# One-hots of the source keys for three strips per VectorE operation instead of two

**Profiler page.** One profiled execution on the slowest core, in us unless ns is written; L12 is line 12 of the kernel. 1 busy time (PEld: TensorE's weight loads), 2 busy tenths in 40 slices (PEclk: granted clock), 3 DMA queues, 4 the chain that ended last, 5 costly groups with the idle time before them and its releaser, 6 DMA issues.

```text
span 632.5 us, 13074 instructions
## 1 busy us (share of the span) xinstructions
PE 594.6 (94%) x5565; PEld 368.8 (58%) x5565; DVE 330.2 (52%) x688; ACT 252.7 (40%) x552; POOL 64.8 (10%) x68
## 2 busy tenths in 40 slices
PE   6789798989999989999999999999999999999996
PEld 5677687755566644744447644448544458444456
DVE  6999989979999946612214521116411118201124
ACT  0378967757666615502114311116111117011223
POOL 5650115411100000000000000000000000000004
PEclk9899999999999999999999999999999999999999
DMA  4990000000000000100000100000100000100024
GB/s 149 326 298 7 3 4 29 7 5 5 5 5 1 6 4 3 34 1 1 1 1 2 34 1 1 1 1 2 35 1 1 1 1 1 34 2 1 1 60 145
DMA packets 13321, 19.23 MB, mean 30 GB/s; under 512 B 2263, under 2 KB 7397, under 8 KB 13251
## 3 DMA queue, kind: packets, MB, share of 16 engines
q1 hardware_dynamic: 12099, 16.00, 8.3%
q0 software_dynamic: 1152, 2.20, 1.4%
HBM read 16.26 MB, written 1.60 MB: 28 GB/s over the span
## 4 chain that ended last, share of the span: by engine, by line
PE 57%; DMA 1%; DVE 1%; POOL 1%; ACT 1%; issue 0%; POOLq 0%; SPq 0%; DVEq 0%
PE bank L1399 41%; PE bank L1460 7%; PE bank L1435 6%; PE bank L1430 2%; DMA h_pieces<-x 1%; POOL h_pieces L1591 1%; DVE bn_stats L1615 1%; ACT h L1533 1%; PE bank L257 0%; DVE bn_small L1621 0%; PE bank L283 0%; ACT bn_small L1529 0%; POOLq L1354 0%; SPq L1373 0%; DVE bn_small L1626 0%
## 5 line engine op out<-in xcount | busy, mean ns | idle before, releaser
L1399 PE MATMUL bank<-adj,h_pieces 128*128 128x504 bf16 (+1 forms) x1372 | 263.5, 351 | 0.0
L1399 PEld LDWEIGHTS bank<-adj,h_pieces 128*128 128x128 f16 x1372 | 123.0, 97 | 141.4 <-issue 10.2
L1615 DVE BATCH_NORM_STATS2 bn_stats<-bank 128x6 f32<-128x504 f32 (+1 forms) x70 | 42.7, 627 | 221.1 <-PE bank L1435 220.6
L1002 ACT ACTIVATE adj<-bank 128x450 bf16<-128x450 f32 x175 | 95.0, 549 | 56.8 <-PE bank L860 53.6
L1514 ACT ACTIVATE h<-bank 128x504 f32<-128x504 f32 (+1 forms) x28 | 15.2, 544 | 226.5 <-PE bank L1399 226.5
L488 DVE TENSOR_TENSOR h<-iota_lo,h 128x1536 bf16<-128x1536 bf16 (+2 forms) x95 | 86.8, 914 | 10.0 <-PE bank L860 7.7
L494 PE MATMUL bank<-adj,h_pieces 128*128 128x450 bf16 x343 | 82.6, 352 | 1.1 <-POOL adj L625 1.1
L883 PE MATMUL bank<-h,adj 128*17 128x40 f32 (+11 forms) x1752 | 75.8, 202 | 7.7 <-DVE h L669 5.5
L852 PE MATMUL bank<-h 128*128 128x75 bf16 x1064 | 68.1, 199 | 15.7 <-DVE h L488 14.4
L852 PEld LDWEIGHTS bank<-h 128*128 128x128 bf16 x1064 | 55.0, 98 | 44.5 <-DVE h L488 22.9
L883 PEld LDWEIGHTS bank<-h,adj 128*17 128x17 f32 x1752 | 65.7, 101 | 12.7 <-DVE h L669 10.3
(11 more groups left out here) (163 smaller groups left out, 383.2 us busy)
## 6 DMA issues: line engine op xcount, KB each, us to landing
adj<-attr SPq DMA_DIRECT2D x1, 2524.5 KB
adj<-attr SPq DMA_DIRECT2D x1, 1963.5 KB, 14.7
weights<-wpack SPq DMA_DIRECT2D x5, 323.0 KB, 2.9
out<-h SPq DMA_DIRECT2D x6, 256.0 KB
adj<-attr SPq DMA_DIRECT2D x1, 1402.5 KB, 5.9
adj<-attr SPq DMA_DIRECT2D x2, 561.0 KB, 5.2
h<-mpack SPq DMA_DIRECT2D x5, 179.0 KB, 2.3
adj<-order SPq DMA_DIRECT2D x2, 202.0 KB, 2.5
```

The costliest lines, as they stand in the source:

```text
L1002: nc.scalar.activation(out_view(u), bank_view(n % CNT_BANKS), ACT.Copy).then_inc(s_ev, 1)
L1399: last = nc.tensor.matmul(agg_ps[b][:, 0:w], hp[:, k, s, :], adj[:, k, c * LW:c * LW + w], start=(k == 0 and s == 0), stop=stop and s == p ...
L1615: V.bn_stats(stats[:, h, ds(c * 6, 6)], w1_bank(c, h)).then_inc(st_done, 1)
```

**Old kernel.**

| | us |
|---|---|
| time, median of 3 | 633.62 |
| span of the profiled execution | 632.5 |
| PE busy | 594.6 (94%) |
| DVE busy | 330.2 (52%) |
| DVE busy of 16 us, 48 to 64 / 64 to 80 / 96 to 112 | 15.26 / 15.62 / 15.82 |
| PE busy of the same 16 us | 14.60 / 12.65 / 14.40 |
| DVE busy of 16 us, 144 to 160 / 176 to 192 / 208 to 224 | 14.04 / 14.70 / 13.90 |
| PE busy of the same 16 us | 14.74 / 15.10 / 14.97 |
| PE waited for the source one-hots, 16 to 116 us | 7.8 (10 times) |
| PE waited for the source one-hots, 116 to 222 us | 6.6 (7 times) |
| DVE waited for PE ahead of source one-hots, 116 to 222 us | 7.7 (9 times) |

**Computes.**

```python
h = relu(layernorm(x))                       # 3125 x 128
for l in range(5):
    agg_x = segment_sum(h[src], dst, n) + h
    agg_e = segment_sum(edge_attr @ EW[l].T + EB[l], dst, n) + EB[l]
    t = concat([agg_x, agg_e], 1) @ W1[l].T + B1[l]      # 3125 x 256
    t = relu(batch_norm(t) * BNW[l] + BNB[l])
    h = t @ W2[l].T + B2[l]                  # relu in all layers but the last
return x + h
```

**Patch.**

`PAIR` goes from 2 to 3, so each of the two VectorE operations writes three strips, 2304 and 1368 elements on each partition instead of 1536 and 912. There are still two slots, each larger: two new SBUF tensors hold half of them, the others lie in space of `h1`. The overflow batches move by at most two strips, to multiples of three. Some small scratch views of the first layer's weights move, and the buffer for dynamic DMA descriptors is set to 8192.

```diff
-PAIR = 2
-OV_AT = (56, 60, 74, 98, 124, 148, 170)
+PAIR = 3
+OV_AT = (57, 60, 75, 99, 126, 150, 171)
@@
+            lo_spare = sb(ctx, "lo_onehots", [P, PAIR * SG * P], BF16)
+            a_spare = sb(ctx, "a_onehots", [P, PAIR * SG * AP], BF16)
@@
-            lo_oh = [carve(PAIR * SG * P), h1[:, 1, LO_AT:LO_AT + PAIR * SG * P // 2].bitcast(BF16)]
-            a_oh = [carve(PAIR * SG * AP) for _ in range(SLOTS)]
+            lo_oh = [carve(PAIR * SG * P), lo_spare[:, :]]
+            a_oh = [h1[:, 1, LO_AT:LO_AT + PAIR * SG * AP // 2].bitcast(BF16), a_spare[:, :]]
@@
-            ab0, ub0 = a_oh[0][:, 0:8].bitcast(F32), a_oh[0][:, 8:12].bitcast(F32)
+            ab0, ub0 = (lo_oh[0][:, 4 * HID + 8 * D + a:4 * HID + 8 * D + b].bitcast(F32) for a, b in ((0, 8), (8, 12)))
@@
-            at = LO_AT + PAIR * SG * P // 2
+            at = LO_AT + PAIR * SG * AP // 2
@@
-    nc = bacc.Bacc("TRN2", target_bir_lowering=False, num_devices=1)
+    nc = bacc.Bacc("TRN2", target_bir_lowering=False, num_devices=1, dynamic_dma_scratch_size=8192)
```

**Estimate beforehand.** VectorE and TensorE were taken to wait for each other in turn, TensorE setting the pace after 68 strips. 633.6 + 4 (overflow batches) + 4 (target one-hots) - 1.7 (VectorE's saving) = 640 us, range 633.5 to 646.

**Effect.** Slower: a run takes 2.2% more time than it did.

The kernel with batches of three took 647.57 us (median of 5 runs, 647.17 to 650.07) against 633.62 us; the ratio is 1.0225 with a 95% interval of 1.0212 to 1.0239. That is 14 us slower. The direction was forecast, the size was not: 640 us and at most 646 us had been expected.

A forecast was written before the change was run, and what follows sets the result against it.

The forecast's parts named there:

- target one-hots: First 68 strips: third one waits for the batch's first step; 0.5 us for each of 22 batches, 4 us net of 11.
- early overflow batches: Two overflow batches in the first 68 strips: TensorE's stall 0.6 us longer at each, 1 us in all.
- The saving of VectorE: Fewer, longer one-hot operations: at most 9 us, counted 4.5 us, of which about 1.7 us in the first 68 strips.
- The late overflow batches: Five overflow batches after strip 68: both slots taken, TensorE's stall 0.6 us longer at each, 3 us in all.
- The way to the other side: Target one-hots don't bind, all 4.5 us saved count, overflow stalls partly caught up: 631 us; faster had chance 0.14.

**Why the prediction had the direction and missed the size.**

**What the time is made of.** The change is 14 us slower because a longer batch of source one-hots lengthens every point at which VectorE may start only on a report of TensorE, and TensorE soon has nothing to do until the batch is written. From the start of a batch on VectorE to TensorE's next counts it is now 2.20 us instead of 1.56. There are two such points. One is the overflow batch, which takes one of the only two slots: with a buffer of its own for it, the kernel with batches of three took 634.6 us instead of 647.6. The other is the one-hots of the edge targets, with two slots for three steps of a batch: a third slot alone gave 639.4 us, and VectorE's wait ahead of them fell from 10.8 to 1.4 us. Not all of these 13.0 and 8.1 us was added by the change, as both lags were there before, only shorter: the third slot also gives 3.0 us to two strips a batch. With both removed three strips a batch took 631.9 us and two strips a batch 631.6 us: the difference of 13.5 us was down to 0.2, give or take some 2. With the new buffers and the smaller descriptor buffer but two strips a batch, and the overflow batches at their old strips, the kernel took 634.1 us, so the buffers cost nothing. What the new places of the overflow batches cost by themselves no run shows.

**Where the forecast of 640 us fell short.** It added 6.3 us to the time before, and the strips of the profiled execution took 13.0 us more. The table spreads the 2.3 us that it gave to the first 68 strips (4 us for the target one-hots less 1.7 us saved) evenly over them; the rest are differences of the two traces, in us.

| stretch | forecast | measured | TensorE idle longer | TensorE busy longer |
|---|---|---|---|---|
| ahead of the first counts | 0 | 1.2 | 0.3 | 0.9 |
| to strip 46 | 1.6 | 3.9 | 1.8 | 2.1 |
| strips 46 to 68, with the two early overflow batches | 1.7 | 5.4 | 3.6 | 1.8 |
| from strip 68, with the five late ones | 3.0 | 2.5 | 3.1 | -0.6 |

The steps that failed are two terms. The price of the two early overflow batches was put too low, and that of a lower granted clock was put at nothing. The first batch, also put at nothing, adds 1.2 us.

**The saving of VectorE: right in size.** The prediction put it at 4.5 us of start-to-start time in all, next to nothing of it on the path after strip 68. In the trace after, a batch of three lasts 2.06 us from its start to the next operation's (118.31 to 120.37) and a batch of two lasted 1.42 us before (105.16 to 106.58): 0.07 us for each three strips, 4.1 us for 58 of them. With the overflow batches in a buffer of their own and a third target slot the strips from 68 on took 84.9 us with three a batch and 85.9 us with two, so the saving is worth about 1 us there. The Trainium skill (VectorE: DVE Perf Modes, in the section on the TRN2 errata) says that operations reading SBUF pay a fixed cost for each instruction; by that rule, the trace agrees, with about 0.17 us in the fit from 256 to 1536 elements.

**The late overflow batches: right.** Forecast were 0.6 us more at each of five. The stall went from 1.20 to 1.84 us, and the stretch from strip 68 on grew by 2.5 us, from 91.3 to 93.8. With overflow batches in their own buffer 8.4 us went away there with three a batch, and 5.4 us with two a batch in the kernel that also has the third target slot.

**The early overflow batches: forecast 1 us, in a stretch that grew by 5.4.** This is the term that was most wrong. The prediction counted two stalls, each about 0.6 us longer, and some 0.7 us of the target one-hots' lag fall into the same stretch. From the copy of the first overflow batch to strip 68 the kernel took 19.3 us for twelve strips before (112.5 to 131.8) and 22.7 us for eleven after (119.6 to 142.3); eleven at the old pace would be 17.7. Strips 56 and 60 had been two batches apart; 57 and 60 are one, so the full batch between them has an overflow batch on either side. The timeline of the kernel after at 118 to 128 us shows what happens there (start, us, engine, line, idle before):

```profile
118.31 1.36 DVE L490 TENSOR_TENSOR h<-iota_lo,h 128x2304 bf16<-128x2304 bf16 x1 [0.60 <-PE bank L862]
...
120.37 2.20 DVE L671 TENSOR_TENSOR h<-h,adj 128x440 f32<-128x440 f32 x2
120.51 0.38 PE L854 MATMUL bank<-h 128*128 128x75 bf16 x6 [1.12 <-DVE h L490]
...
121.96 1.82 PE L885 MATMUL bank<-h,adj 128*17 128x29 f32 x38 [1.05 <-DVE h L671]
...
123.82 0.62 DVE L671 TENSOR_TENSOR h<-h,adj 128x440 f32<-128x440 f32 x1 [1.26 <-PE bank L885]
...
126.16 1.36 DVE L490 TENSOR_TENSOR h<-iota_lo,h 128x2304 bf16<-128x2304 bf16 x1 [1.38 <-PE bank L862]
...
128.36 0.38 PE L854 MATMUL bank<-h 128*128 128x75 bf16 x6 [0.31 <-DVE h L490]
```

Here VectorE and TensorE wait for each other in turn, six times in ten microseconds, and the granted clock falls to 0.88 in 119 to 123 us and 0.70 in 123 to 127 us. A buffer of their own for the overflow batches took 2.5 us of this stretch back, a third target slot 0.8. How the rest divides between the places of the overflow batches, the low clock and a wait for ScalarE at 137 us (1.2 us, 0.4 before) is not settled by these runs.

**The target one-hots: mechanism right, size about right.** The prediction found that the third target one-hot of a batch waits for the batch's own first step. It reckoned 0.5 us for each batch (its own four parts add up to 4.16 us and not 4.25, which changes little) and let key work and present waits take two thirds of it back. To strip 46, where no overflow batch runs, VectorE's waits ahead of the target one-hots went from 2.6 us (4 times) to 7.6 us (11 times). TensorE was idle there for 1.8 us more, where the forecast has 1.6 us net; the other 2.1 us are matmuls that took longer at a lower clock (0.92 instead of 0.96). The kernel with an own overflow buffer does the same work up to there, and its trace, at a granted clock of 0.96, took 80.7 us, 1.7 us above the 79.0 of before; the trace after, at 0.92, took 82.9. With a third slot this stretch was 75.1 us with three strips a batch and 75.4 us with two, so apart from the clock the growth is this wait's.

**The clock was left out.** TensorE was busy 4.1 us longer with the same matmuls, at a granted clock of 0.90 instead of 0.97 from 16 to 68 us. After a pause of 1.28 us the clock read 0.58 from 47 to 51 us, and 0.50 in the first of these, the lower of the two levels (1.2 GHz of 2.4). The Trainium skill (TensorE: Matmul & The Clock Gate, What's actually happening) says that the throttled clock is the default and that activity releases it; by that rule, the trace agrees. A pause does not always have this price: with an own overflow buffer the same 43 to 47 us, with a pause of 1.27 us, were followed by the full clock, and the two traces were 2.2 us apart at strip 46. Over whole executions the granted clock was 0.979 to 0.986 in all five of the kernel after, and 0.985 to 0.997 in those of the kernel before.

**The way to the other side** (the target wait doesn't bind, the overflow stalls are caught up, 631 us) did not happen, but the runs show how far off it lay: with a third target slot and an overflow buffer it is 631.9 us.

**What to carry to other kernels.**

A batch of a producer with two slots should be judged by the lag from its start to the consumer's next work, not by its cost per element: wherever the producer has to wait for the consumer's report, the whole batch lies on the path. Before making it longer, list the other sets of buffers that the same engine fills in the same order (here the target one-hots and the small overflow batches) and see that each is deep enough for the new batch. A small batch that takes a full slot brings the lag of the full batch behind it: here TensorE stood idle for 1.84 us at an overflow batch of two groups, where a full batch has eighteen. Short pauses of TensorE can cost twice, as the clock granted after them may be the lower one (0.58 after one pause, 1.00 after the same pause in another execution), so a forecast from waits alone should leave room above.

**What the hardware showed that was not expected.**

In the kernels with a third target slot and a separate overflow buffer VectorE ran almost without a pause, and one of GpSimd's subtractions of 128x512 took 9.69 us (8.95 us with three strips a batch), where the next one took 1.12 us while VectorE was idle. In both kernels it ended 1.0 us after VectorE's last operation. GpSimd's addition of an overflow batch was queued behind it, ScalarE waited for that addition, and TensorE waited for ScalarE, 4.71 us (3.99 us with three strips a batch). With two strips a batch that took back before strip 68 (33.7 to 39.0 us) what the overflow buffer gave after it (91.3 to 85.9 us).

Such long subtractions are not new: one took 5.80 us at 96 us in the kernel before, and one took 9.68 us at 93 us with two strips a batch and the third target slot alone. There TensorE waited for ScalarE no more than 0.2 us at a time. The harm came where the addition of an overflow batch stood behind the long one.

The Trainium skill (SBUF — State Buffer, SBUF: two separate sides) describes a port pair that VectorE and GpSimd share as an exclusive lock, held by one instruction while the other engine is blocked, also when the VectorE operation has two inputs in SBUF and GpSimd's reads SBUF, as both do here. By that rule, the trace agrees in that GpSimd's subtraction ends 1.0 us after VectorE's last operation, near the 1.12 us that it takes undisturbed; that the lock is the cause is argued from this and not shown by a run. That a single GpSimd operation can last over a dozen VectorE operations (fifteen began between 112.01 and 121.70 us) is what was not expected.
